# A two-layer decoder on one core: the second stage's projection split among the first score blocks, and the previous sample's last normalisation placed between the first maxima

## The chip, the cores and the metric

The kernel runs on one core of one Trainium2 chip. The metric is the device time of one launch in microseconds (us). TensorE does matmuls into PSUM (eight banks of 128 partitions x 512 float32 values, called `PS` in the kernel), VectorE, ScalarE and GpSimd do the elementwise work, and SyncE issues the DMAs. Each engine takes its instructions in program order, and engines wait for each other by semaphores.

## The reference, cut to what matters

Input x is 16 samples of 256 tokens x 256 values. Six sublayers follow one another, each with a residual and a layer norm: a fast/slow memory attention, a windowed attention, **a mixture of two encoder layers**, a causal attention, a gated matrix memory, and a mixture of 34 small MLPs. The change touches the third, the second stage of the kernel. For each sample two of four experts are chosen, and each is a whole encoder layer:

```python
qkv = x @ iw.T + ib
q, k, v = jnp.split(qkv, 3, axis=-1)                 # 16 heads of 16
scores = jnp.einsum('bhqd,bhkd->bhqk', q, k) / scale
attn = jax.nn.softmax(scores, axis=-1)
o = jnp.einsum('bhqk,bhkd->bhqd', attn, v)...
o = o @ ow.T + ob
x = _layernorm(x + o, n1w, n1b)
ff = jax.nn.relu(x @ l1w.T + l1b) @ l2w.T + l2b
return _layernorm(x + ff, n2w, n2b)
```

The sublayer's result is the gate-weighted sum of the two experts' results; it is added to x and normalised once more.

## The kernel before, in words

Each engine runs four phases: `phase1` (sublayers 1 and 2, eight pairs of samples), `phase2` (sublayer 3, sixteen samples), `phase3` and `phase4`. The attention code (`pe_attention`, `act_attention`, `dve_attention`) is shared by phases 1 and 2.

In phase 2 an iteration `it` is one sample, and its two experts `e` = 0, 1 take the place of a pair of samples. The order of work on each engine is written out by hand.

**TensorE** (`pe_phase2`): the body calls `pe_attention`, a loop over i = 0 to 21. Step i computes `scores(i)` (two heads, queries on the partitions, for the row maxima; only for i below 16) into banks 0 and 1 or 2 and 3 by turns, and from i = LAG = 6 on `scores_t(i-6)`, the same scores with keys on the partitions, from which the maxima are subtracted by a matmul. `scores(p)` waits for the maximum of p-2. `turn_max(0)` at i = 5 transposes the split maxima of the first four blocks; `scores_t(0)` needs them as `maxT`. Every second step runs `values`. Then come the output projection, the up-projection (L1113) and the down-projection (L1124) of both experts, `two["y2"]` telling that an expert's is done. The function `beside(i)` puts other work in the loop: at i = 0 the whole Q and K projection of the next sample, `project_qk(it + 1)` (L1056, 32 matmul instructions in the profile), then the wait for this sample's stacked operands `stacked_loaded` and for `two["var"](it-1, 4)`; at i = 2 `turn(it - 1)`, the transposes of the previous sample's final result y.

**VectorE** (`dve_phase2`): the body runs `dve_attention`: for p = 0 to 15 a maximum over 128x1024 scores (L391); after each fourth one the split of the maxima into two float32r parts (L402, L403); `copy_max` (L381) takes the turned maxima to `maxT`. Later come `residual` (L1208 and the statistics L437 to L442), `norm` (L446, L1216, L1217), the ReLUs, and at the end of the body, per expert, `residual` and `norm` of the second layer norm, then the gate-weighted sum (L1247, L1250), its statistics, and the last normalisation into `y`. GpSimd computes 1/sqrt (`pool_rstd`, L453) between statistics and normalisation.

**ScalarE** evacuates the next sample's Q and K (L1151) once `two["qk"]` says so, makes their high parts (L330, L332), and then evacuates the turned y; the rest of its body is the exponentials (L360), the evacuations and half of the ReLUs. **GpSimd** makes the low parts of Q and K (L1272, four instructions of 128x512, in `low(it + 1)`), then `xb` (L1281, two), and later the 1/sqrt values. **SyncE** stores the high and low parts to DRAM and loads them back as `stacked_q` and `stacked_k`, once the last `scores_t` is done; it loads weights of the chosen experts and stores the previous result.

Of the kernel before, what the change touches and what calls it, by code (L numbers as in the profile page):

```python
# [13 lines left out]
P = 128  # L14
# [47 lines left out]
def build(nc, d, out):  # L62
    with ExitStack() as ctx:
# [89 lines left out]

        def rows_of(j):

            return slice(64 * j, 64 * j + 64)
# [10 lines left out]
        def pe_attention(pe, it, a, mask, win, project_out, early_out, stacking=True, beside=None, between=None):  # L167
# [23 lines left out]
            def scores(p):  # L191

                s, g, base = p // BLOCKS, p % BLOCKS, 2 * (p % 2)
# [69 lines left out]
            def turn_out(s):  # L263
# [3 lines left out]
                for qt in range(2):  # L267
                    for g in range(4):
                        last = pe.transpose(PS[:, qt, g * P:(g + 1) * P],
                                            out_of(s, g)[:, qt * P:(qt + 1) * P], identity[:, :])  # L270
                last.then_inc(a["outturned"].sem, 1)

            def turn_normed(s):
# [3 lines left out]
                pe_turn(pe, o, 2, 2, 2 * s).then_inc(a["oturned"].sem, 1)  # L277
# [62 lines left out]
        def act_attention(act, it, a, win, scale=1.0, stacking=True, low=None):  # L340
# [14 lines left out]
            for n in range(UNITS):  # L355
# [7 lines left out]
                if n == 2 * (HEAD_PAIRS + 3 - LAG) + 1:  # L363
                    act.wait_ge(*a["oturned"](it, 1))
                    act_turned(act, oT, 2, 2, 0).then_inc(a["oT"].sem, 1)
            keep_out(QUADS - 1)
            act.wait_ge(*a["oturned"](it, 2))
            act_turned(act, oT, 2, 2, 2).then_inc(a["oT"].sem, 1)

        def dve_attention(dve, it, a, win, between=None, stacking=True):  # L370
# [16 lines left out]
            for p in range(HEAD_PAIRS):  # L387
                h = 2 * (p % BLOCKS)
                dve.wait_ge(*a["scores"](it, p + 1))
                src = PS[:, 2 * (p % 2):2 * (p % 2) + 2, :].rearrange("p b (q k) -> p (b q) k", q=2)[:, :, 0:win]  # L390
# [14 lines left out]
                if p % BATCH_PAIRS == 1 and b > 0:  # L405
                    copy_max(b - 1)
            copy_max(BATCHES - 1)
            for s in range(2):
                dve.wait_ge(*a["outturned"](it, s + 1))
                heads = PS[:, 0:2, :].rearrange("p q (h e) -> p q h e", e=32)  # L410
# [547 lines left out]
        QK_BANK, V_BANK = (4, 6), (5, 6)  # L958
# [89 lines left out]
        def pe_phase2(pe):  # L1048
            def project_qk(it):

                pe.wait_ge(*in2(it, 16))
                pe.wait_ge(*loaded2["qkv"](it, 32))
                for e in range(2):
                    for blk in range(4):
                        for ki in range(KT):
                            last = pe.matmul(PS[:, QK_BANK[e] + blk // 2, (blk % 2) * SEQ:(blk % 2 + 1) * SEQ],  # L1056
                                      w_qkv[:, e, ki * 768 + blk * P:ki * 768 + (blk + 1) * P], xT[:, ki, 0:SEQ],
                                      start=(ki == 0), stop=(ki == 1))
                    last.then_inc(two["qk"].sem, 1)
# [10 lines left out]
            def body(it, first, final):  # L1070
                def beside(i):
                    if i == 0:
                        if first:
                            pe.wait_ge(*att2["input"](it, 1))
                        if not final:
                            project_qk(it + 1)
                        pe.wait_ge(*stacked_loaded(it, 16 * 12))
                        if not first:
                            pe.wait_ge(*two["var"](it - 1, 4))
                    if i == 2:  # L1080
# [13 lines left out]
                def project_out(e):  # L1094
                    if e == 0:
                        pe.wait_ge(*loaded2["out"](it, 32))
                    for t in range(2 * e, 2 * e + 2):
                        for ki in range(KT):
                            last = pe.matmul(PS[:, 3 + e, (t % 2) * DIM:(t % 2 + 1) * DIM], oT[:, ki, tokens(t)],
# [19 lines left out]
                for e in range(2):  # L1119
                    pe.wait_ge(*two["h_act"](it, 2 * (e + 1)))  # L1120
                    pe.wait_ge(*two["h_dve"](it, 2 * (e + 1)))
                    for tt in range(2):
                        for ki in range(FB):
                            last = pe.matmul(PS[:, e, tt * DIM:(tt + 1) * DIM], hidden2(e, ki)[:, tokens(tt)],  # L1124
# [3 lines left out]
            def turn(it):  # L1128
                pe.wait_ge(*two["x3"](it, 1))
                pe_turn(pe, y, 4, 2).then_inc(two["x3turned"].sem, 1)  # L1130

            project_qk(0)
# [9 lines left out]
        def act_phase2(act):  # L1142
            def project(it, first):

                bias0 = 2 * 768 + DIM
                for e in range(2):
                    act.wait_ge(*two["qk"](it, e + 1))
                    for dst, n in ((qT, 0), (kT, 1)):
                        for blk in range(KT):
                            col = bias0 + 2 * n + blk  # L1150
                            last = act.activation(dst[:, blk, e * SEQ:(e + 1) * SEQ],  # L1151
                                                  PS[:, QK_BANK[e] + n, blk * SEQ:(blk + 1) * SEQ], ACT.Identity,
# [6 lines left out]
            def turned(it):  # L1159
                act.wait_ge(*two["x3turned"](it, 1))  # L1160
                act.wait_ge(*stored2(it, 0))
                act_turned(act, yT, 4, 2).then_inc(two["x3T"].sem, 1)
# [26 lines left out]
        def dve_phase2(dve):  # L1189
# [13 lines left out]
            def body(it, final):  # L1203
                restart(dve, dve_chain)

                def residual(e, bank):

                    link(dve, dve_chain, dve.tensor_tensor(  # L1208
                        halves(rr, e), PS[:, bank, :].rearrange("p (t f) -> p t f", t=2), halves(xb, e), ALU.add))
                    dve_stats(dve, rr, two["var"], 2, 2 * e)  # L1210

                def norm(e, k, w, start):

                    dve.wait_ge(*two["rstd"](it, k))
# [988 lines left out]
```

## Time and profile before

| | |
|---|---|
| median of 3 runs | 4623.94 us (4618.0, 4623.94, 4623.95) |
| the profiled execution, its own time | 4619.48 us |
| its span in the profile | 4617.7 us |
| TensorE busy | 3780.1 us (82%) |
| VectorE busy | 2417.0 us (52%) |
| ScalarE busy | 1396.9 us (30%) |
| GpSimd busy | 722.1 us (16%) |
| mean granted TensorE clock | 0.862 of full speed |

The span runs from the first to the last instruction; the execution's own time is 1.8 us longer. The clock is given as a share of 2.4 GHz, so that 0.50 is 1.2 GHz and 1.00 is 2.4 GHz. Phase 2 begins at about 1127 us and ends at about 2614 us of the span.

### The profile page before, as it was taken

Reading aid. Unit: us, or ns where it says so; the run is one execution under the profiler, and the core shown is the slowest. Engines: PE = TensorE matmul, PEld = TensorE weight load, DVE = VectorE, ACT = ScalarE, POOL = GpSimd, SP = SyncE. Lnnn points to the kernel's source line nnn. Section 1 sums busy time; section 2 is a strip of 40 time slices with the busy share of each in tenths; the row PEclk is TensorE's granted clock in tenths of the full one; section 3 lists DMA queues with packets and bytes.
Section 4 is the critical chain, followed back from the end, with each engine's and each line's share of the span. In section 5 each row is a group of like instructions: output and inputs, shape, how many; then the busy total and the mean of one; then the engine's idle time right before and its main releaser. Section 6 shows DMA issues by size and latency. Waiting matters only on the chain.

```text
span 4617.7 us, 66174 instructions
## 1 busy us (share of the span) xinstructions
PE 3780.1 (82%) x23936; PEld 2992.3 (65%) x23936; DVE 2417.0 (52%) x5229; ACT 1396.9 (30%) x2627; POOL 722.1 (16%) x598
## 2 busy tenths in 40 slices
PE   5777777776688888898898777777759999999995
PEld 3555655555466666676676555555548888888884
DVE  4554555553365556556556344545455555555556
ACT  1333232233234333323432222222223333333331
POOL 0000000000011111111111000000013333333332
PEclk8888888888798998998998866666669999999997
DMA  2000000002665765666575100110030000000001
GB/s 76 10 24 24 18 20 24 24 10 95 119 192 137 153 184 164 144 181 175 134 172 158 37 28 28 41 37 28 29 101 11 14 10 14 10 14 10 14 7 37
DMA packets 143667, 312.43 MB, mean 68 GB/s; under 512 B 19514, under 2 KB 65594, under 8 KB 135362
## 3 DMA queue, kind: packets, MB, share of 16 engines
q1 hardware_dynamic: 143554, 310.73, 24.9%
q8 instruction: 94, 1.54, 0.1%
q14 instruction: 19, 0.16, 0.0%
HBM read 247.22 MB, written 63.47 MB: 67 GB/s over the span
## 4 chain that ended last, share of the span: by engine, by line
issue 66%; PE 26%; POOL 6%; DVE 1%; DMA 1%; SPq 1%; ACT 0%; POOLq 0%; DVEq 0%; ACTq 0%
PE PS L1870 16%; PE PS L1881 8%; POOL rstd L453 1%; POOL k_low L1272 1%; POOL xb L1289 1%; POOL xb L1281 1%; POOL q_low L1272 1%; POOL hvar L1785 1%; POOL xb L928 0%; PE PS L1113 0%; PE PS L1124 0%; SPq L562 0%; PE PS L249 0%; PE PS L1056 0%; DVE neg_max L391 0%
## 5 line engine op out<-in xcount | busy, mean ns | idle before, releaser
L391 DVE TENSOR_REDUCE neg_max<-PS 128x4 f32<-128x1024 f32 (+1 forms) x384 | 429.3, 1132 | 246.9 <-PE PS L203 245.8
L360 ACT ACTIVATE prob<-PS 128x512 f32<-128x512 f32 (+1 forms) x768 | 389.8, 560 | 364.4 <-PE PS L231 363.2
L453 POOL TENSOR_TENSOR rstd<-var_eps,minus_half 128x2 f32<-128x2 f32 (+1 forms) x136 | 103.8, 764 | 2505.7 <-DVE var_eps L442 2505.7
L1952 DVE SCALAR_TENSOR_TENSOR acc<-PS,route,acc 128x256 f32<-128x256 f32 x1088 | 451.3, 477 | 52.3 <-PE PS L1881 47.4
L1993 POOL TENSOR_TENSOR h_low<-hidden_t,h_high 128x512 fp32r<-128x512 f32 x272 | 352.6, 1296 | 735.9 <-ACT h_high L1918 735.9
L1870 PE MATMUL PS<-x_high,w_high 128*128 128x512 f32 x1088 | 427.8, 393 | 26.4 <-DVEq L1971 26.4
L1870 PE MATMUL PS<-x_low,w_high 128*128 128x512 f32 x1088 | 427.5, 393 | 0.0
L1870 PE MATMUL PS<-x_high,w_low 128*128 128x512 f32 x1088 | 424.1, 390 | 0.0
L1943 DVE TENSOR_TENSOR hidden_t<-silu_g,PS 128x512 f32<-128x512 f32 x272 | 187.3, 689 | 435.6 <-ACT silu_g L1916 435.6
L1916 ACT ACTIVATE silu_g<-PS 128x512 f32<-128x512 f32 x272 | 162.8, 599 | 554.0 <-PE PS L1870 554.0
L1881 PE MATMUL PS<-w_high,h_low 128*128 128x256 f32 x1088 | 307.9, 283 | 0.0
L1881 PE MATMUL PS<-w_low,h_high 128*128 128x256 f32 x1088 | 307.8, 283 | 0.0
L1881 PE MATMUL PS<-w_high,h_high 128*128 128x256 f32 x1088 | 306.5, 282 | 0.6 <-POOL h_low L1993 0.6
L1113 PE MATMUL PS<-xnT,w_up 128*128 128x256 f32 x1024 | 229.6, 382 | 22.0 <-ACT xnT L429 22.0
L1870 PEld LDWEIGHTS PS<-x_high,w_high 128*128 128x128 f32 x1088 | 206.0, 189 | 62.3 <-issue 26.5
L203 PE MATMUL PS<-stacked_k,stacked_q 64*128 64x256 f32 (+1 forms) x1536 | 220.2, 374 | 31.9 <-DVE neg_max L391 29.6
L1918 ACT ACTIVATE h_high<-hidden_t 128x512 fp32r<-128x512 f32 x272 | 172.0, 632 | 216.1 <-DVE hidden_t L1943 216.1
L1870 PEld LDWEIGHTS PS<-x_high,w_low 128*128 128x128 f32 x1088 | 205.0, 188 | 44.8
L1113 PEld LDWEIGHTS PS<-xnT,w_up 128*128 128x128 f32 x1024 | 191.9, 190 | 54.4 <-ACT xnT L429 29.6
L1870 PEld LDWEIGHTS PS<-x_low,w_high 128*128 128x128 f32 x1088 | 206.0, 189 | 32.5
L1124 PE MATMUL PS<-w_down,prob 128*128 128x256 f32 x1024 | 223.6, 379 | 0.0
L203 PEld LDWEIGHTS PS<-stacked_k,stacked_q 64*128 64x128 f32 x1536 | 150.3, 230 | 109.8 <-DVE neg_max L391 53.8
(320 smaller groups left out, 7009.8 us busy)
## 6 DMA issues: line engine op xcount, KB each, us to landing
w_down<-in_f_down SPq DMA_DIRECT2D x32, 1408.0 KB, 9.5
w_up<-in_f_up SPq DMA_DIRECT2D x32, 1028.0 KB, 10.7
w_qkv<-in_f_qkv SPq DMA_DIRECT2D x32, 898.0 KB, 12.4
w_out<-in_f_out SPq DMA_DIRECT2D x32, 640.0 KB, 14.4
stacked_q<-scratch_q_high SPq DMA_DIRECT2D x64, 256.0 KB, 8.3
stacked_k<-scratch_k_high SPq DMA_DIRECT2D x64, 256.0 KB, 16.6
w_expert<-in_experts SPq DMA_DIRECT2D x34, 384.0 KB, 3.0
cT<-in_ctxT SPq DMA_DIRECT2D x16, 512.0 KB, 4.8
```

Source lines behind the costliest of these rows:

```text
L203: last = pe.matmul(PS[:, base + j, slot_of(qt)], stacked_q[rows_of(j), g, s * SEQ + qt * P:s * SEQ + (qt + 1) * P], stacked_k[rows_of(j), ...
L360: act.activation(prob[:, n % PROBS, :, 0:win], src, ACT.Exp, scale=scale).then_inc(a["exp"].sem, 1)
L391: dve.tensor_reduce(neg_max[:, h:h + 2, :].rearrange("p h q -> p (h q)"), src, AX.X, ALU.max, negate=True).then_inc(a["max"].sem, 1)
L1113: last = pe.matmul(PS[:, 4 * e + blk // 2, (blk % 2) * SEQ:(blk % 2 + 1) * SEQ], w_up[:, e, ki * DFF + blk * P:ki * DFF + (blk + 1) * P], ...
L1124: last = pe.matmul(PS[:, e, tt * DIM:(tt + 1) * DIM], hidden2(e, ki)[:, tokens(tt)], w_down[:, e, ki * DIM:(ki + 1) * DIM], start=(ki == 0 ...
L1870: last = pe.matmul(PS[:, 2 * (n % 2) + m, :], w[:, j, col:col + INNER], x_half[:, ki, g * TOK:(g + 1) * TOK], start=(ki == 0 and k == 0), ...
L1881: last = pe.matmul(PS[:, 4 + 2 * (n % 2) + t // 2, (t % 2) * DIM:(t % 2 + 1) * DIM], h_half[:, n % SLOTS, tokens(t)], w[:, j, 2 * KT * INN ...
L1916: act.activation(silu_g[:, n % 2, :], PS[:, 2 * (n % 2), :], ACT.Silu).then_inc(four["silu"].sem, 1)
L1918: act.activation(h_high[:, n % SLOTS, :], hidden_t[:, n % 2, :], ACT.Copy).then_inc(four["high"].sem, 1)
L1943: dve.tensor_tensor(hidden_t[:, n % 2, :], silu_g[:, n % 2, :], PS[:, 2 * (n % 2) + 1, :], ALU.mult)\
L1952: last = dve.scalar_tensor_tensor(out=acc[:, tile, :], in0=PS[:, 4 + 2 * (n % 2) + t // 2, (t % 2) * DIM:(t % 2 + 1) * DIM], scalar=route4 ...
L1993: pool.tensor_tensor(h_low[:, n % SLOTS, :], hidden_t[:, n % 2, :], h_high[:, n % SLOTS, :].bitcast(F32), ALU.subtract).then_inc(four["low ...
```

## The change

The work is the same; its order and the banks of PSUM differ.

- Blocks of scores with even p now use banks 2 and 3, with odd p banks 0 and 1 (`score_bank`), in both phases that share the attention code; `turn_out` and `turn_normed` swap their banks too.
- `project_qk(it, e)` does one expert. Half 0 stands at i = 2, half 1 at i = 3, each ahead of that step's scores, in banks (5, 6) and (7, 4). The waits that guard the banks of the down-projection, `two["var"](it-1, 3)` and `(it-1, 4)`, stand at i = 1 and i = 3.
- `turn(it - 1)` and the wait for the next sample's `input` move from i = 2 to i = 5.
- On VectorE the body ends with the second layer norm of expert 0. `second_residual(it-1, 1)` opens the next body ahead of the first maximum; `second_norm(it-1, 1)`, `combine(it-1)` and `last_norm(it-1)` stand behind the maxima of p = 0, 1 and 2.
- The output projection uses banks (1, 4) in place of (3, 4), the down-projection (0, 4) in place of (0, 1), and the turned y bank 5 in place of 4. Bodies 0 and 15 of VectorE are written out apart from the loop.

```diff
+        def score_bank(p):
+            return 2 * ((p + 1) % 2)
...
-                s, g, base = p // BLOCKS, p % BLOCKS, 2 * (p % 2)
+                s, g, base = p // BLOCKS, p % BLOCKS, score_bank(p)
...
+                if beside is not None:
+                    beside(p)
             copy_max(BATCHES - 1)
...
-        QK_BANK, V_BANK = (4, 6), (5, 6)
+        QK_BANK, V_BANK = ((5, 6), (7, 4)), (5, 6)
+        OUT_BANK, DOWN_BANK, X3_BANK = (1, 4), (0, 4), 5
...
+            def project_qk(it, e):
+
+                if e == 0:
+                    pe.wait_ge(*in2(it, 16))
+                    pe.wait_ge(*loaded2["qkv"](it, 32))
+                for blk in range(4):
+                    for ki in range(KT):
+                        last = pe.matmul(PS[:, QK_BANK[e][blk // 2], (blk % 2) * SEQ:(blk % 2 + 1) * SEQ],
...
                 def beside(i):
                     if i == 0:
-                        if first:
+                        pe.wait_ge(*stacked_loaded(it, 16 * 12))
+                    if i == 1 and not first:
+                        pe.wait_ge(*two["var"](it - 1, 3))
+                    if i in (2, 3) and not final:
+                        if i == 2 and first:
                             pe.wait_ge(*att2["input"](it, 1))
-                        if not final:
-                            project_qk(it + 1)
-                        pe.wait_ge(*stacked_loaded(it, 16 * 12))
-                        if not first:
+                        if i == 3 and not first:
                             pe.wait_ge(*two["var"](it - 1, 4))
-                    if i == 2:
+                        project_qk(it + 1, i - 2)
+                    if i == LAG - 1:
                         if not final:
                             pe.wait_ge(*att2["input"](it + 1, 1))
...
+            def second_residual(it, e):
+                dve.wait_ge(*two["y2"](it, e + 1))
+                dve.wait_ge(*two["xpb"](it, e + 1))
+                residual(e, DOWN_BANK[e])
+
+            def second_norm(it, e):
+                link(dve, dve_chain, norm(it, e, 3 + e, w_down, FB * DIM + DIM))
...
+            def body(it, first, final):
+                restart(dve, dve_chain)
+
+                def beside(p):
+                    if not first and p < 3:
+                        (second_norm, combine, last_norm)[p](*((it - 1, 1) if p == 0 else (it - 1,)))
...
+                if not first:
+                    second_residual(it - 1, 1)
+                dve_attention(dve, it, att2, SEQ, first_residual, False, beside)
...
+                second_residual(it, 0)
+                second_norm(it, 0)
+
             evacuate_values(0, (2, 3))
...
+            body(0, True, False)
+            with dve.Fori(1, BATCH - 1) as it:
+                body(it, False, False)
+            body(BATCH - 1, False, True)
+            second_residual(BATCH - 1, 1)
+            second_norm(BATCH - 1, 1)
+            combine(BATCH - 1)
+            last_norm(BATCH - 1)
```

## Rows read from the trace of the kernel before

**Rows 1.** Windows, one sample: length; busy PE, PEld, DVE, ACT, POOL; clock; DMA.
```profile
1806.35:1895.10 88.75, 78.63 (x526) 59.61 (x525) 50.10 (x94) 31.51 (x65) 13.46 (x13) 0.90 0.63 155
```

**Rows 2.** Timeline, TensorE at one seam: start, us, engine, line, operation.
```profile
1794.63 13.98 PE L1124 MATMUL PS<-w_down,prob 128*128 128x256 f32 x64
1808.45 7.07 PE L1056 MATMUL PS<-xT,w_qkv 128*128 128x256 f32 x32
1815.45 0.73 PE L203 MATMUL PS<-stacked_k,stacked_q 64*128 64x256 f32 x8
...
1827.30 0.79 PE L222 MATMUL PS<-maxT,pick_head 64*128 64x512 f32 x2 [0.67 <-DVE maxT L381]
```

**Rows 3.** Timeline, VectorE, same seam; in brackets idle time, releaser.
```profile
1808.70 0.69 DVE L1208 TENSOR_TENSOR rr<-PS,xb 128x512 f32<-128x512 f32 x1 [1.98 <-PE PS L1124]
...
1811.48 0.73 DVE L446 TENSOR_SCALAR xn<-rr,mv,rstd 128x256 f32<-128x256 f32 x2 [0.81 <-POOL rstd L453]
...
1813.80 0.75 DVE L1247 SCALAR_TENSOR_TENSOR rr<-xn,gate_weight,x 128x512 f32<-128x512 f32 x1
...
1817.62 0.73 DVE L446 TENSOR_SCALAR y<-rr,mv,rstd 128x256 f32<-128x256 f32 x2 [0.91 <-POOL rstd L453]
1818.32 4.62 DVE L391 TENSOR_REDUCE neg_max<-PS 128x4 f32<-128x1024 f32 x4
1822.97 0.45 DVE L402 CAST max_split<-neg_max 128x32 fp32r<-128x32 f32 x1
1823.45 1.20 DVE L403 TENSOR_TENSOR max_split<-neg_max,max_split 128x32 fp32r<-128x32 f32 x1
...
1826.84 0.41 DVE L381 CAST maxT<-PS 128x256 fp32r<-128x256 f32 x1
```

**Rows 4.** Timeline of SyncE's queue, the last loads of the stacked operands.
```profile
1772.39 0.90 SPq L1000 DMA_DIRECT2D stacked_k<-scratch_k_low  x2
```

**Rows 5.** DMA issues of the same stretch; last number: median us to landing.
```profile
stacked_k<-scratch_k_low SPq DMA_DIRECT2D x2, 256.0 KB, 20.4
```

**Rows 6.** Timeline of ScalarE at the same seam.
```profile
1815.55 0.84 ACT L1151 ACTIVATE qT<-PS,w_qkv 128x256 f32<-128x256 f32 x2 [1.88 <-PE PS L1056]
```

**Rows 7.** Timeline of GpSimd at the same seam.
```profile
1816.79 0.70 POOL L453 TENSOR_TENSOR rstd<-var_eps,minus_half 128x2 f32<-128x2 f32 x1 [5.35 <-DVE var_eps L442]
1818.38 1.29 POOL L1272 TENSOR_TENSOR q_low<-qT,q_high 128x512 fp32r<-128x512 f32 x1 [0.89 <-ACT k_high L332]
...
1823.34 2.48 POOL L1281 TENSOR_TENSOR xb<-x,w_out 128x512 f32<-128x512 f32 x2
```

**Rows 8.** Timeline, VectorE: before the up-projection, and at the last seam.
```profile
1869.79 1.67 DVE L446 TENSOR_SCALAR xn<-rr,mv,rstd 128x256 f32<-128x256 f32 x2 [0.82 <-POOL rstd L453]
...
2533.12 0.19 DVE L403 TENSOR_TENSOR max_split<-neg_max,max_split 128x32 fp32r<-128x32 f32 x1
```

**Rows 9.** Timeline of TensorE in samples 0 and 1.
```profile
1190.24 9.09 PE L1056 MATMUL PS<-xT,w_qkv 128*128 128x256 f32 x32 [41.51 <-DMA w_qkv<-in_f_qkv]
...
1296.45 0.79 PE L222 MATMUL PS<-maxT,pick_head 64*128 64x512 f32 x2 [0.67 <-DVE maxT L381]
```

**Rows 10.** Timeline of VectorE in sample 0, the first turned maxima.
```profile
1208.25 0.41 DVE L381 CAST maxT<-PS 128x256 fp32r<-128x256 f32 x1
```

**Rows 11.** Windows of 1 us; behind the busy times, the granted clock.
```profile
1818.00:1819.00 1.00, 0.50 (x4) 0.43 (x4) 1.00 (x3) 1.00 (x3) 0.62 (x1) 0.91 0.83 315
...
1835.00:1836.00 1.00, 1.00 (x8) 0.66 (x6) 1.00 (x1) 0.16 (x1) 0.00 (x0) 0.55 0.00 0
...
1300.00:1301.00 1.00, 0.74 (x12) 0.54 (x14) 0.94 (x1) 0.72 (x2) 0.00 (x0) 1.00 1.05 406
```

**Rows 12.** Timeline, VectorE, first gate-weighted sum, samples 0, 1, 7.
```profile
1282.97 0.75 DVE L1247 SCALAR_TENSOR_TENSOR rr<-xn,gate_weight,x 128x512 f32<-128x512 f32 x1
...
1369.97 0.75 DVE L1247 SCALAR_TENSOR_TENSOR rr<-xn,gate_weight,x 128x512 f32<-128x512 f32 x1
...
1902.57 0.75 DVE L1247 SCALAR_TENSOR_TENSOR rr<-xn,gate_weight,x 128x512 f32<-128x512 f32 x1
```

More of the change, by code:

```diff
@@ L1048, in pe_phase2 @@
         def pe_phase2(pe):
[L1049 to L1059, printed above, removed]
+            def project_qk(it, e):
[5 more added lines that the diff above has]
+                        last = pe.matmul(PS[:, QK_BANK[e][blk // 2], (blk % 2) * SEQ:(blk % 2 + 1) * SEQ],
+                                  w_qkv[:, e, ki * 768 + blk * P:ki * 768 + (blk + 1) * P], xT[:, ki, 0:SEQ],
+                                  start=(ki == 0), stop=(ki == 1))
+                last.then_inc(two["qk"].sem, 1)
             def project_v(e, bank):
@@ L1129, in turn @@
                 pe.wait_ge(*two["x3"](it, 1))
-                pe_turn(pe, y, 4, 2).then_inc(two["x3turned"].sem, 1)
-            project_qk(0)
+                pe_turn(pe, y, X3_BANK, 2).then_inc(two["x3turned"].sem, 1)
+            for e in range(2):
+                project_qk(0, e)
             for e in range(2):
@@ L1161, in turned @@
                 act.wait_ge(*stored2(it, 0))
-                act_turned(act, yT, 4, 2).then_inc(two["x3T"].sem, 1)
+                act_turned(act, yT, X3_BANK, 2).then_inc(two["x3T"].sem, 1)
             def body(it, first, final):
@@ L1201, in dve_phase2, with residual @@
             row = lambda w, e, start: w[:, e, start:start + DIM].unsqueeze(1).to_broadcast([P, 2, DIM])
[L1203 to L1217 removed]
+            def residual(e, bank):
+                link(dve, dve_chain, dve.tensor_tensor(
+                    halves(rr, e), PS[:, bank, :].rearrange("p (t f) -> p t f", t=2), halves(xb, e), ALU.add))
+                dve_stats(dve, rr, two["var"], 2, 2 * e)
@@ new lines, in norm @@
+            def norm(it, e, k, w, start):
+                dve.wait_ge(*two["rstd"](it, k))
+                link(dve, dve_chain, dve_normalise(dve, xn, rr, 2, 2 * e))
+                link(dve, dve_chain, dve.tensor_tensor(halves(xn, e), halves(xn, e), row(w, e, start), ALU.mult))
+                return dve.tensor_tensor(halves(xn, e), halves(xn, e), row(w, e, start + DIM), ALU.add)
+            def second_residual(it, e):
+                dve.wait_ge(*two["y2"](it, e + 1))
+                dve.wait_ge(*two["xpb"](it, e + 1))
+                residual(e, DOWN_BANK[e])
```

66 lines of the change are left out of this document (28 added, 38 removed).

## The prediction

> **What bounds the kernel now.** I read the page first for the shares, then the windows view for one sample of the second stage, then the timelines of the engines across the seam between two samples. The windows view shows that a sample takes 88.75 us, of which TensorE is busy 78.6 [rows 1]. The rest is lost in the seam. The reader is to follow it on TensorE: the down-projection of sample 6 ends at 1808.6 (start 1794.63 + 13.98), the next sample's projection fills 1808.45 to 1815.5, two score blocks 0.7 us more, and then TensorE is mostly waiting until `scores_t(0)` at 1827.30, which VectorE's `maxT` releases [rows 2]. So the seam is 1827.30 - 1808.6 = 18.7 us long, and the projection's 7 us lie inside it. The rest of the sample, 88.75 - 18.7 = 70.05 us, runs from `scores_t(0)` to the end of the down-projection; the change leaves its order as it is.
>
> Within the seam VectorE sets the end. The timeline of VectorE shows it: from the residual at 1808.70 to `copy_max` at 1826.84 it has nearly no idle time but the two waits for GpSimd's 1/sqrt, 0.81 and 0.91 us [rows 3]. The projection hides under this chain, and so does everything of ScalarE.
>
> **What the change costs and gives, in the fourteen seams with a projection.** No instruction is removed or added. Sums run on the clock of rows 3, from the residual at 1808.70.
>
> *VectorE's chain.* Residual, statistics and variance end at 1811.48 - 0.81 = 1810.67. Six maxima run without a break: four take 4.62, and the two between L403's end at 1824.65 and `copy_max` at 1826.84 about 2.2, so I count 1.13 from the start of one to the next instruction. The norm with its two affine steps takes 13.80 - 11.48 = 2.32. The gated sum with its statistics takes 17.62 - 0.91 - 13.80 = 2.91 [rows 3]. New order: 1810.67, maximum 0 to 1811.80, norm to 1814.12, maximum 1 to 1815.25, gated sum to 1818.16, maximum 2 to 1819.29, then the last normalisation. Both 1/sqrt waits are gone: the first is covered by maximum 0 (GpSimd has the value at 1811.48), the second (0.7 on GpSimd [rows 7]) by maximum 2. That is 0.81 + 0.91 = 1.7 us given back, before contention.
>
> *TensorE.* `scores(0)` and `scores(1)` start at once, 0.7 [rows 2]; half 0 takes 3.5 (7.0/2), to 1812.65; `scores(2)` 0.35; half 1 to 1816.5; `scores(3)`. All are ready ahead of maxima 0 to 3 (1810.7, 1814.1, 1818.2, 1820 or later), so the projection stays hidden; uncovered it would cost up to 7. The halves end 1.0 later than the projection did (1816.5 against 1815.45). The new turn of y waits for y ahead of `scores(5)`, and that block waits for maximum 3, which VectorE runs after y anyway: 0. The wait for the stacked operands comes 6.8 earlier, but they were issued by 1773.3 and the last land some 20.4 later, at 1794, 14 us ahead [rows 4, 5]: 0. Each other wait guards a bank that was read by 1811: 0. The bank numbers alone cost nothing, and the same in the first stage, whose waits stay the same.
>
> *ScalarE and GpSimd.* ScalarE's last four evacuations begin at 1815.55 with the projection's end [rows 6], so now 1.0 later; it is idle otherwise, and `xb`, the stores and the loads behind have tens of us. But GpSimd's `q_low`, 1818.38 before, now starts at 1819.4 and its six instructions (four of `low`, two of `xb`) of 1.24 each, (23.34 - 18.38)/4, run to 1826.9 [rows 7]. Here lies the doubtful part.
>
> *VectorE against GpSimd.* While GpSimd is at these, VectorE's small instructions between SBUF buffers stop: L403 took 1.20 in the seam, 0.19 in the last seam, where `low` is absent, and the two-part normalisation took 1.67 beside a GpSimd instruction, 0.73 alone [rows 3, 8]. The maxima, which read PSUM, kept their 1.13. So what stops waits for the end of a whole GpSimd instruction. Before, only the split (L402, L403: 22.97 to 24.6) met GpSimd. Now the last normalisation, at 1819.3, starts 0.1 ahead of `q_low`. I take it that its first half (0.37) runs and its second waits for `q_low`'s end at about 1820.8, so y is done at 1821.1 in place of 1820.0. Maximum 3 ends at 1822.3; the split catches the boundary of a GpSimd instruction near 1822.4 with its first part and the next with its second, near 1823.8; maxima 4 and 5 (2.27) bring `copy_max` to 1826.2. Before it was 1826.84: the seam is 0.6 shorter. Both ends: with no stop of the normalisation, the split ends near 1822.6 and the seam is 1.9 shorter; with both halves stopped it is 0.5 longer.
>
> The Trainium skill (SBUF — State Buffer, "Who interferes with whom") says that VectorE and GpSimd share one pair of ports under an exclusive lock, so that the loser stands for the whole instruction of the other, and that issue order decides who loses. The trace agrees, by L403's 1.20 for 0.19. By the page's words it can be either engine that loses, which is rivals 2 and 4 below.
>
> *The clock.* In the long idle part TensorE's granted clock falls to 1.2 GHz, at 1818.8 (0.91 of that window), and is back at 1835.9 (0.55), 8.6 us after `scores_t(0)` at 1827.30. In sample 1 `scores_t(0)` came at 1296.45 and full clock at 1300.0, 3.55 after [rows 2, 9, 11]. From gated sum to gated sum sample 1 took 1369.97 - 1282.97 = 87.00, sample 7 1902.57 - 1813.80 = 88.77 [rows 3, 12]. So 5.05 us more at the low level in work that TensorE bounds costs 1.77. TensorE still idles from 1816.9 to the end of the seam but for short pieces, so the clock still falls; when it returns is not in the change's hands. Samples 2 to 6 took (1813.80 - 1369.97)/5 = 88.77 each, so nearly all are of the long kind before. If the seam gets shorter the return won't stay at this place, and I take a third of the samples to be of the short kind: 0.6 a sample. Ends: 0 (all long) and 1.8.
>
> *Sample 0.* Before, TensorE waited 41.5 us for the weights, ran the projection from 1190.24 to 1199.3, and then began the scores [rows 9]. The weights came last there, so the stacked operands were in place. Now two score blocks and maxima go ahead of it and a third between its halves; only maximum 3 is left behind its end, at 1200.0, then the split, 0.4 (`low` comes 2.9 behind the projection's end, as 1818.38 stands to 1815.45, so at 1202.6), and two maxima: `copy_max` at 1203.9, before 1208.25 [rows 10]. That is 4.3 once.
>
> *Last seam.* No projection, no `low`: 1.7 less one stop of the split behind `xb`: 0.7.
>
> *Sum.* 14 x (0.6 + 0.6) + 4.3 + 0.7 = 21.8 us off the profiled execution's 4619.48: 4597.7. That execution lay 4.5 below the median of the runs, 4623.94, so the median comes out between 4598 and 4602; I say 4600.
>
> **The rivals.**
>
> 1. *The seam's gain is eaten (no change, 0.26).* Both halves of the normalisation stop at GpSimd, or the return of the clock stays at its place, so that a seam shorter by some tenths only lengthens the part at the low level. For it: samples 2 to 6 took 88.77 on the mean and sample 7 88.77 again, as if the return of the clock paced them. Against it: sample 1 took 87.00, so the pace is no fixed one, and 0.6 is a shift of size. Then only samples 0 and 15 give something: 5 off, 4614 to 4619.
> 2. *GpSimd yields (faster by more, 0.17).* `q_low` comes a few tenths later, or VectorE's second half is first. Seam 1.9 shorter, clock return 0.8: 14 x 2.7 + 5 = 43 off, 4577 to 4581.
> 3. *Forecast (0.42)*, 4590 to 4608 of its own.
> 4. *Slower (0.12).* The port decides against VectorE at each instruction: both halves of the normalisation and both parts of the split wait for one of 1.24 each. That is 5.0 of stops against 1.25 before (22.97 to 24.65 less the 0.4 of the work itself), 3.7 more, less the 1.7 given back: 2.0 a seam, 14 x 2.0 - 5 = 23 on the other side, 4643. With three stops it is 0.8 a seam, 4626; so it decides from the fourth.
> 5. Anything else, 0.03, of either sign.
>
> By the Trainium skill's exclusive lock (the same section) either 2 or 4 would come out, 4579 or 4643, by who issues first.
>
> **How the numbers follow.** A measurement of this kernel tells 0.2% (9 us) from no change. Faster: the forecast, rival 2 and a little of rival 1's lower edge: 0.61. Within: 0.27. Slower: 0.12. The range reaches from rival 2's time to somewhat above the median of before, 4577 to 4626; it leaves out rival 4's far part and some below.
>
> **What would show it.** Right: the first L446 of the last normalisation follows L391 without idle time; L1056 in two groups of 16 with L203 between; L203 following L1124; `copy_max` 17.5 after the residual where it was 18.1. L446 of y near 1.8 in place of 0.73 confirms the stop. Sample periods that vary between 86 and 88.7 confirm the clock's part; periods all of 88.75 confirm rival 1. The prediction is wrong if PE idles ahead of L203 at a seam's start for the stacked operands, if a maximum waits for a half of the projection, or if the split takes over 2.5.

## The result, and the profile after

| | before | after |
|---|---|---|
| median | 4622.77 us (4 runs, 4618.0 to 4623.95) | 4581.19 us (4 runs, 4579.85 to 4581.73) |
| ratio, 95% interval | 1 | 0.9911 (0.9898 to 0.9924) |
| profiled execution, its span | 4617.7 us | 4579.9 us |
| mean granted TensorE clock | 0.862 | 0.870 |

The kernel became 41.6 us faster, inside the range of 4577 to 4626 but outside the forecast's own 4590 to 4608. The profiled spans differ by 37.8 us. The forecast was 4600, 23 us below the kernel before, so the gain is nearly twice the predicted one, and the time is that of rival 2 (4577 to 4581).

The windows view of the changed kernel, each window from one sample's first `scores_t` matmul to the next one's, answers to [rows 1]: length; busy PE, PEld, DVE, ACT, POOL; clock; DMA.

```profile
1720.71:1806.35 85.64, 76.78 (x525) 58.17 (x525) 49.50 (x94) 31.48 (x65) 13.47 (x14) 0.94 0.67 169
1806.35:1893.07 86.72, 77.72 (x525) 58.66 (x525) 49.69 (x94) 31.41 (x65) 13.48 (x14) 0.93 0.66 166
1893.07:1979.50 86.43, 77.25 (x525) 58.34 (x525) 49.50 (x94) 31.40 (x65) 13.47 (x14) 0.93 0.67 168
1979.50:2065.44 85.94, 76.93 (x524) 58.26 (x524) 49.48 (x94) 31.40 (x65) 13.50 (x14) 0.94 0.65 167
```

Samples took 88.75 us each before; now they go round a cycle of four lengths with a mean of 86.18. TensorE is busy for less time too (77.2 on the mean of the four, for 78.6): the same instructions ran for less time at the low clock.

The timeline of TensorE at the seam of samples 6 and 7 answers to [rows 2]:

```profile
1787.74 2.11 PE L1133 MATMUL PS<-w_down,prob 128*128 128x256 f32 x9
1789.78 0.74 PE L207 MATMUL PS<-stacked_k,stacked_q 64*128 64x256 f32 x8
1790.45 3.72 PE L1063 MATMUL PS<-xT,w_qkv 128*128 128x256 f32 x16
1794.10 0.50 PE L207 MATMUL PS<-stacked_k,stacked_q 64*128 64x256 f32 x4
1794.54 3.72 PE L1063 MATMUL PS<-xT,w_qkv 128*128 128x256 f32 x16
...
1806.35 0.79 PE L226 MATMUL PS<-maxT,pick_head 64*128 64x512 f32 x2 [0.67 <-DVE maxT L385]
```

The first scores follow the down-projection without idle time, and the projection stands in two groups of 16. From the end of the down-projection, 1787.74 + 2.11 = 1789.85, to 1806.35 the seam is 16.50 us long, where it was 18.69. It is 16.50 in all fourteen seams that hold a projection. From 1806.35 on the sample's order is the old one, and the end comes, as before, from VectorE's `maxT` (0.67 us of idle time, released by L385).

The timeline of VectorE, same seam, answers to [rows 3]:

```profile
1789.88 0.69 DVE L1215 TENSOR_TENSOR rr<-PS,xb 128x512 f32<-128x512 f32 x1 [1.93 <-PE PS L1133]
...
1791.78 1.22 DVE L395 TENSOR_REDUCE neg_max<-PS 128x4 f32<-128x1024 f32 x1
1792.92 0.73 DVE L452 TENSOR_SCALAR xn<-rr,mv,rstd 128x256 f32<-128x256 f32 x2
...
1796.37 0.74 DVE L1237 SCALAR_TENSOR_TENSOR rr<-xn,gate_weight,x 128x512 f32<-128x512 f32 x1
...
1800.35 0.73 DVE L452 TENSOR_SCALAR y<-rr,mv,rstd 128x256 f32<-128x256 f32 x2
1801.00 1.22 DVE L395 TENSOR_REDUCE neg_max<-PS 128x4 f32<-128x1024 f32 x1
1802.25 0.19 DVE L406 CAST max_split<-neg_max 128x32 fp32r<-128x32 f32 x1
1802.47 1.23 DVE L407 TENSOR_TENSOR max_split<-neg_max,max_split 128x32 fp32r<-128x32 f32 x1
1803.62 2.34 DVE L395 TENSOR_REDUCE neg_max<-PS 128x4 f32<-128x1024 f32 x2
1805.89 0.41 DVE L385 CAST maxT<-PS 128x256 fp32r<-128x256 f32 x1
```

The two waits for 1/sqrt have no bracket any more: a maximum lies in each. From the residual to `copy_max` it is 16.01 us, where it was 18.14. The last normalisation took 0.73, the time that it takes alone: it wasn't stopped. Only L407 still shows a stop, 1.23.

Timelines of ScalarE and GpSimd answer to [rows 6, 7]:

```profile
1798.30 0.84 ACT L1161 ACTIVATE qT<-PS,w_qkv 128x256 f32<-128x256 f32 x2 [2.52 <-PE PS L1063]
```

```profile
1801.12 1.28 POOL L1302 TENSOR_TENSOR q_low<-qT,q_high 128x512 fp32r<-128x512 f32 x1 [1.06 <-ACT k_high L336]
```

`q_low` began at 1801.12, when the normalisation (1800.35 + 0.73 = 1801.08) had just ended. The forecast had it 0.1 us behind the normalisation's start; it came 0.77 behind.

Windows of 1 us answer to [rows 11]; the clock is the last number but two:

```profile
1801.00:1802.00 1.00, 0.77 (x4) 0.42 (x4) 1.00 (x2) 1.00 (x3) 0.88 (x1) 0.78 0.99 383
...
1814.00:1815.00 1.00, 1.00 (x7) 0.68 (x6) 0.97 (x1) 0.11 (x1) 0.00 (x0) 0.50 0.83 322
1815.00:1816.00 1.00, 0.84 (x8) 0.37 (x7) 0.80 (x3) 0.97 (x2) 0.00 (x0) 0.89 0.07 25
```

The clock still falls, during 1801 to 1802, and is back during 1815 to 1816, 8.86 us after `scores_t(0)`. In the three samples behind this one it is back after 7.48, 6.38 and 5.77 us.

Sample 0 answers to [rows 9, 10] on VectorE: `copy_max` 4.37 us earlier.

```profile
1203.88 0.41 DVE L385 CAST maxT<-PS 128x256 fp32r<-128x256 f32 x1
```

**Where the 37.8 us came from.** Up to the first `scores_t`: 4.4, of which 0.6 is no work of the change (the weights of sample 0 landed 0.6 us earlier in this execution: its projection began at 1189.64 and not at 1190.24). From there to the first one of sample 15, 1327.3 us before and 1291.3 after: 36.0, of which 14 seams gave 14 x 2.19 = 30.7, the last seam, 16.32 long for 17.36, gave 1.0, and the clock the other 4.3, or 0.3 a sample. Behind that point the changed kernel was 2.6 us longer, in stages that the change leaves as they are; from the last down-projection to the end the thirteen traces of this case run from 2013.8 to 2017.9 us (2013.9 and 2016.9 in these two), so that is no more than their scatter. The first stage, whose banks changed too, kept its length: its last matmuls (L700, in the changed kernel L706) stand at 1125.72 and 1125.45 us.

### The profile page after: what moved, and what is told of

Read it like the earlier page. It is cut to its first block, busy times and chain, and to the rows that moved or that the text cites. A ratio compares the mean times of both kernels' runs of the same rounds, so it can differ in the third digit from the quotient of the medians.

```text
span 4579.9 us, 66164 instructions
## 1 busy us (share of the span) xinstructions
PE 3762.2 (82%) x23936; PEld 2976.5 (65%) x23936; DVE 2409.2 (53%) x5229; ACT 1394.9 (30%) x2627; POOL 721.6 (16%) x598
## 4 chain that ended last, share of the span: by engine, by line
issue 64%; PE 28%; POOL 5%; DVE 1%; DMA 1%; SPq 1%; ACT 0%; POOLq 0%; DVEq 0%; ACTq 0%
PE PS L1900 16%; PE PS L1911 8%; POOL rstd L459 1%; POOL k_low L1302 1%; POOL xb L1319 1%; POOL xb L1311 1%; POOL q_low L1302 1%; PE PS L1122 1%; PE PS L1133 1%; POOL hvar L1815 1%; POOL xb L934 0%; PE PS L253 0%; PE PS L226 0%; SPq L568 0%; DVE neg_max L395 0%
## 5 line engine op out<-in xcount | busy, mean ns | idle before, releaser
L207 PE MATMUL PS<-stacked_k,stacked_q 64*128 64x256 f32 (+1 forms) x1536 | 204.3, 351 | 81.7 <-DVE neg_max L395 47.5
L207 PEld LDWEIGHTS PS<-stacked_k,stacked_q 64*128 64x128 f32 x1536 | 139.4, 212 | 155.8 <-issue 85.1
```

The lines of the kernel that those rows point to most:

```text
L207: last = pe.matmul(PS[:, base + j, slot_of(qt)], stacked_q[rows_of(j), g, s * SEQ + qt * P:s * SEQ + (qt + 1) * P], stacked_k[rows_of(j), ...
```

## The experiments

Kernels 1 to 4 ran on one chip (the kernel before: 4623.12 us there), 7 to 10 on another (4634.54), and 5, 6 and 11 together in a third series (4633.26). So they are compared by their ratios to the kernel before, and by seams and sample lengths in their traces. The ratios of 5 to 11 flatter them: the kernel before was 11 us slower on the second chip and 10 in the third series than on the first, and the changed kernel was not run there. By its ratio experiment 8 is 22 us faster than the change, by its trace 11.5 in the second stage. Where the two differ, the seams and sample lengths decide. "Period" is the distance from one sample's first `scores_t` to the next.

**1. TensorE's part alone.** VectorE keeps its old order.

```diff
-                dve_attention(dve, it, att2, SEQ, first_residual, False, beside)
+                dve_attention(dve, it, att2, SEQ, first_residual, False)
...
+                for e in range(2):
+                    second_residual(it, e)
+                    second_norm(it, e)
+                combine(it)
+                last_norm(it)
```

> TensorE as in the changed kernel (projection in two halves behind the first two score blocks, same banks), VectorE in its old order (second layer norm, gated sum and last normalisation all ahead of maximum 0). If VectorE's chain alone sets the seam's end, both 1/sqrt waits are back, the seam is 18.7 us again and a sample takes 88.75; only sample 0 keeps its 4 us: 4614 to 4620. If TensorE's new order makes the gain, the seam stays near 16.5 and the time near 4581.

Measured 4654.99 us, ratio 1.0064 (1.0047 to 1.0081): slower. Both expectations missed. TensorE's timeline, and then VectorE's:

```profile
1824.62 3.72 PE L1063 MATMUL PS<-xT,w_qkv 128*128 128x256 f32 x16
1835.00 0.80 PE L207 MATMUL PS<-stacked_k,stacked_q 64*128 64x256 f32 x4 [6.65 <-DVE neg_max L395]
1835.73 5.43 PE L1063 MATMUL PS<-xT,w_qkv 128*128 128x256 f32 x16
```

```profile
1833.72 3.48 DVE L395 TENSOR_REDUCE neg_max<-PS 128x4 f32<-128x1024 f32 x3
1841.63 1.22 DVE L395 TENSOR_REDUCE neg_max<-PS 128x4 f32<-128x1024 f32 x1 [4.43 <-PE PS L207]
```

The second half stands behind `scores(2)`, which needs the first maximum, and in the old order VectorE reaches it only when the end of the sample is done. TensorE idles 6.65 us, runs the half at the low clock (5.43 for 3.72), and the fourth maximum waits 4.43 for the scores behind it. The seam was 21.9 to 22.9 us, where 18.7 or 16.5 were expected.

**2. VectorE's part alone.** TensorE runs the whole projection ahead of the first scores, as before.

```diff
                     if i == 0:
...
+                        if not final:
+                            project_qk(it + 1, 0)
...
+                            project_qk(it + 1, 1)
+                        pe.wait_ge(*stacked_loaded(it, 16 * 12))
```

> VectorE as in the changed kernel (a maximum ahead of each part of the previous sample's end), TensorE with both halves of the projection ahead of the first score block, as before the change. If the two parts need each other: maximum 0 can't start before 7.4 us into the seam and 14.1 us of VectorE's chain stand behind it, so the seam is 21.5 to 22 us, 3 longer than before, and the time 4655 to 4670. If the order on VectorE alone makes the gain: 4581 to 4600.

Measured 4703.55 us, ratio 1.0172 (1.0155 to 1.0189), seam 24.6. VectorE's timeline, and then GpSimd's:

```profile
1755.71 1.23 DVE L395 TENSOR_REDUCE neg_max<-PS 128x4 f32<-128x1024 f32 x1 [5.38 <-PE PS L207]
...
1764.29 2.37 DVE L452 TENSOR_SCALAR y<-rr,mv,rstd 128x256 f32<-128x256 f32 x2
1766.58 1.21 DVE L395 TENSOR_REDUCE neg_max<-PS 128x4 f32<-128x1024 f32 x1
1767.82 1.24 DVE L406 CAST max_split<-neg_max 128x32 fp32r<-128x32 f32 x1
1769.10 1.20 DVE L407 TENSOR_TENSOR max_split<-neg_max,max_split 128x32 fp32r<-128x32 f32 x1
```

```profile
1763.96 1.27 POOL L1302 TENSOR_TENSOR q_low<-qT,q_high 128x512 fp32r<-128x512 f32 x1
1765.20 1.31 POOL L1302 TENSOR_TENSOR k_low<-kT,k_high 128x512 fp32r<-128x512 f32 x1
```

The first maximum waits 5.38 for its scores: the projection is uncovered. It also shifts the normalisation behind `q_low`'s start, and all four small parts stop: 2.37 for 0.73, 1.24 and 1.20 for 0.19 each. That is rival 4's mechanism, whole: 3.7 us more than the four parts take alone, where the two parts of the split had 1.27 too much in the kernel before. The maximum between them (1.21), which reads PSUM, isn't touched. With the changed kernel's seam of 16.50 the wait of 5.38 and 2.66 us more of stops (3.70 for its 1.04) give 24.5. The mechanism was expected, the size was not: 21.5 to 22 us left the added stops out, and 4655 to 4670 us was missed by 34. So each half of the change by itself makes the kernel slower, and both together make it faster.

**3. The changed kernel with two more maxima** at the end of VectorE's chain; their results aren't used, so this adds work.

```diff
+                if not stacking and p == 5:
+                    for m in range(2):
+                        dve.tensor_reduce(spare[:, 4 * m:4 * m + 4], src, AX.X, ALU.max, negate=True)
```

> The changed kernel with maximum 5 of each sample taken twice more into a buffer that nothing reads: 2.27 us more in VectorE's chain of each seam. If the seam's length is all that the change moved, the seam is 18.8 again, samples take 88.75 or a little more, and the time is 4615 to 4625. If part of the gain lies elsewhere (another engine, the clock for a reason of its own), it is 4590 to 4612.

Measured 4625.58 us, ratio 1.0006 (0.9997 to 1.0016). That is 0.6 above the expected 4615 to 4625. The seam was 18.72, that of the kernel before to 0.03. The windows view:

```profile
1827.86:1916.51 88.65, 77.37 (x525) 58.53 (x525) 51.77 (x96) 31.41 (x65) 13.40 (x13) 0.92 0.66 162
```

With the old seam length the old period is back, 88.65 for 88.75, and so is the old time. What the change gives in the second stage's body it gives through the seam's length.

**4. The kernel before with one copy more** (0.33 us) ahead of `copy_max`; its result isn't used.

```diff
+                if not stacking and b == 0:
+                    dve.tensor_copy(spare[:, 8:264], PS[:, 7, SEQ:2 * SEQ])
```

> The kernel before with the first copy of the turned maxima made twice, the first time into a buffer that nothing reads: 0.33 us more in VectorE's chain of each seam. If the return of the clock paces the samples of the kernel before, the seam grows from 18.7 to 19.0 and yet the samples still take 88.75, with full clock 7.6 us behind the seam's end in place of 8.6: the span grows by less than 1 us. If nothing paces them, they take 89.1 and the span grows by 5 us.

One run, 4627.61 us. That is 8.1 above the profiled execution of the kernel before, but only 1.5 of it lie between the first `scores_t` of samples 1 and 15, so the periods have to tell. The seam grew to 18.97. The windows view, an early and a late sample:

```profile
1387.77:1476.75 88.98, 78.64 (x526) 59.61 (x526) 50.39 (x95) 31.52 (x65) 13.41 (x13) 0.90 0.65 163
...
2365.26:2454.01 88.75, 77.29 (x524) 58.75 (x525) 50.20 (x95) 31.44 (x65) 13.41 (x13) 0.92 0.61 163
```

The periods start at 88.98, are 88.90 in the middle and come down to 88.75, the value without the copy, in sample 13, while the mean clock of a sample rises from 0.90 to 0.92. A longer seam was paid for in part by less time at 1.2 GHz: full clock is back 8.49 us behind `scores_t(0)` in sample 2 and 7.21 in sample 13. From the first `scores_t` of sample 1 to that of sample 15 it was 1240.98 us, for 1239.52 in the kernel before: 1.5 us where fourteen copies are 4. That is between the two expectations and nearer to pacing: as rival 1 had it, an earlier return of the clock took back most of an addition. It rests on one execution.

**5. The kernel before with GpSimd's `low` held back** until `maxT` is done.

```diff
+                    pool.wait_ge(*att2["maxT"](it, 1))
```

> The kernel before, with GpSimd held back until the first transposition of its second maxima has been done, so that q_low no longer stops VectorE's split of the maxima. Both theories expect the seam (end of the down-projection to the first matmul with maxT) to fall from 18.69 us by the stop, about 1.0 us, to 17.6 to 17.8. Theory A (the return of TensorE's clock paces the samples of the kernel before at 88.75 us): what the seam gives is lost in longer stretches at the low clock, periods stay between 88.6 and 88.8, and the ratio to the kernel before is 0.999 to 1.000. Theory B (a shorter seam counts in full in every sample): 14 x 1.0 = 14 us, periods of 87.7, ratio 0.9965 to 0.9975.

Measured 4600.85 us, ratio 0.9934 (0.9919 to 0.9949), which is 30 us and below both expectations; its trace shows 21.3 of them between the first `scores_t` of samples 0 and 15. Against savings there was no pacing. The windows view:

```profile
1820.27:1907.01 86.74, 77.06 (x524) 58.83 (x524) 50.48 (x94) 31.44 (x65) 13.50 (x13) 0.93 0.66 166
1907.01:1994.36 87.35, 78.70 (x525) 59.86 (x526) 50.60 (x94) 31.52 (x65) 13.51 (x13) 0.91 0.65 167
```

The seam was 17.42, 1.27 less (both L402 and L403 took 0.18 and 0.19), and the periods alternate, 1.49 less on the mean over samples 1 to 14. Theory A fell. Theory B's mechanism held: a seam counts in full, and the clock gave more on top: 20.8 us over these periods, 13 of which hold a shortened seam (16.5 us), so 0.3 a sample.

**6. The changed kernel with one copy more**, the edit of experiment 4.

> The changed kernel with one copy of 0.33 us more at the end of VectorE's chain of every seam; the copy's result isn't used. The seam goes from 16.50 to 16.8 us. Theory B (a seam counts in full): periods 86.18 + 0.33 = 86.5 us on the mean, 5 us in all, ratio to the kernel before 0.9910 + 0.0011 = 0.992. Theory A (the clock's return paces the samples): the changed kernel's periods are not equal as those of the kernel before are, but run in a cycle of four, so it isn't held at one value; the mean moves by anything from nothing to about 0.45 us, ratio 0.991 to 0.9925. A difference of less than 2 us would speak for pacing here too.

Measured 4585.98 us, ratio 0.990 (0.9885 to 0.9916), which can't be told from the change's 0.9911. Seam 16.80. Over samples 1 to 14 the sum was 1207.95 us, for 1205.33: 2.6 where fourteen copies are 4. That lies between the theories and decides nothing.

**7. The last normalisation one maximum later.**

```diff
-                    if not first and p < 3:
-                        (second_norm, combine, last_norm)[p](*((it - 1, 1) if p == 0 else (it - 1,)))
+                    if not first and p in (0, 1, 3):
+                        (second_norm, combine, None, last_norm)[p](*((it - 1, 1) if p == 0 else (it - 1,)))
```

> The changed kernel with the previous sample's last normalisation behind maximum 3 and its split, not behind maximum 2, so that it starts when GpSimd's low parts are running. If a VectorE instruction between SBUF buffers stands until a whole GpSimd instruction ends, its two halves take about 2.4 us in place of 0.73, and the seam grows by about 2.5 us to 19: time 4612 to 4622. If the two engines only share the port, it grows by less than 0.5: 4581 to 4588.

Measured 4634.13 us, ratio 1.0000 (0.999 to 1.001), seam 20.02 to 20.08: 3.5 us more than the change for one place in the order, and the whole gain is gone. The halves stopped as expected, but 19 us were expected for the seam. VectorE's timeline, and then GpSimd's:

```profile
1823.75 0.82 DVE L406 CAST max_split<-neg_max 128x32 fp32r<-128x32 f32 x1
1824.61 1.22 DVE L407 TENSOR_TENSOR max_split<-neg_max,max_split 128x32 fp32r<-128x32 f32 x1
1825.75 2.70 DVE L452 TENSOR_SCALAR y<-rr,mv,rstd 128x256 f32<-128x256 f32 x2
```

```profile
1823.26 1.27 POOL L1302 TENSOR_TENSOR q_low<-qT,q_high 128x512 fp32r<-128x512 f32 x1 [1.05 <-ACT k_high L336]
1824.49 1.28 POOL L1302 TENSOR_TENSOR k_low<-kT,k_high 128x512 fp32r<-128x512 f32 x1
```

Here the split comes first and the normalisation follows it into the same row of GpSimd instructions: 2.70 for 0.73, and 0.82 for 0.19. `scores(5)`, which stands behind the turn of y, comes later as well, and the last maximum ahead of `copy_max` waits 0.87 for it. These three make up the difference: 1.97 + 0.63 + 0.87 = 3.47.

**8. The changed kernel with `low` held back**, the edit of experiment 5.

> The changed kernel, but GpSimd makes the low parts of the next sample's Q and K only once the first turned maxima are copied (maxT). If the split of the first four maxima (L407, 1.23 us where it takes 0.19 alone) is the one stop left in the seam, the seam is 15.4 to 15.5 instead of 16.5, and the time 4562 to 4567. If GpSimd, now busy behind the seam, stops the second split instead and that one is on the path, 4577 to 4590.

Measured 4569.39 us, ratio 0.9863 (0.9847 to 0.9879): faster than the change, and 2.4 us above the first of the two expectations. VectorE's timeline, then the windows view:

```profile
1797.64 0.18 DVE L406 CAST max_split<-neg_max 128x32 fp32r<-128x32 f32 x1
1797.85 0.19 DVE L407 TENSOR_TENSOR max_split<-neg_max,max_split 128x32 fp32r<-128x32 f32 x1
...
1803.64 1.06 DVE L406 CAST max_split<-neg_max 128x32 fp32r<-128x32 f32 x1
```

```profile
1800.70:1886.10 85.40, 77.14 (x524) 58.36 (x524) 50.28 (x94) 31.41 (x65) 13.47 (x13) 0.94 0.68 168
```

The seam is 15.46, 1.04 less: the price of the one stop that the change left. The stop moved to the second split, behind the seam. The periods are 85.38 to 85.44 in samples 2 to 13, 0.78 below the change's mean; a quarter of the seam's gain went into longer stretches at the low clock (7.4 to 8.2 us behind the seam, for 7.1 on the mean).

**9. The changed kernel with 12 matmuls more in each seam**, which keep TensorE busy while it waits. Their product is not read; they add work.

```diff
+                def filler(n):
+                    for _ in range(n):
+                        pe.matmul(PS[:, 6, :], identity16[:, :], causal_mask[:, :, :].rearrange("p t k -> p (t k)"),
+                                  start=True, stop=True)
...
+                    if i == LAG - 2 and not first:
...
+                        filler(7)
...
+                            filler(3)
...
+                        filler(2)
```

> The changed kernel with twelve matmuls of 128x512 in each seam that write a bank nobody reads (7 ahead of scores(4), 3 behind the turn of y, 2 ahead of scores(6)), and one more semaphore for the evacuated bank. They fill TensorE's idle time. If that idle time is what lowers the clock, it stays at 2.4 GHz through the seam; 7.1 us at the low level behind the seam cost 0.35 each, so a sample takes 83.7 in place of 86.2 and the time is 4540 to 4550. If the clock falls all the same, or the fillers delay the score blocks, it is 4580 to 4595.

Measured 4570.15 us, ratio 0.9857 (0.984 to 0.9873); the expected 4540 to 4550 us are a ratio of 0.982 to 0.984, so it missed, and so did the 4580 to 4595 of the other case. The seam was 16.50 as in the change. The windows view:

```profile
1720.89:1804.71 83.82, 76.19 (x537) 57.16 (x538) 49.36 (x94) 31.33 (x65) 13.53 (x14) 1.00 0.69 173
1804.71:1890.81 86.10, 78.93 (x536) 58.83 (x537) 49.51 (x94) 31.41 (x65) 13.47 (x14) 0.96 0.64 166
```

Only each third sample stayed at 2.4 GHz. Those show the price of the low clock at an equal seam: 86.18 - 83.82 = 2.36 us a sample. In the others the clock fell all the same, later.

**10. The kernel before with such matmuls.**

> The kernel before with fillers of the same kind in its seam (5 ahead of the turn of y, 2 each at steps 3, 4, 5 and 3 at step 6). If the idle time lowers the clock, a sample takes 88.75 - 8.6 x 0.35 = 85.7 and the time is 4575 to 4585: as much as the whole change gave, by the clock alone. If the clock falls all the same: 4620 to 4630.

Measured 4629.47 us, ratio 0.9988 (0.9979 to 0.9998). The first part of the split took up to 2.94 us, and ten of the fourteen seams were 20.2 long. In those ten seams seam and clock moved at once. The other four stayed at 18.70, and the samples that end in them took 86.89 to 87.19 us, 1.6 to 1.9 less than 88.75, with full clock back 3.6 to 5.4 us behind their `scores_t(0)`. So the matmuls did give clock back here too, and the longer seams lost it again. VectorE's line of such a long seam, and then GpSimd's:

```profile
1822.01 2.94 DVE L402 CAST max_split<-neg_max 128x32 fp32r<-128x32 f32 x1
```

```profile
1822.41 2.50 POOL L1289 TENSOR_TENSOR xb<-x,w_out 128x512 f32<-128x512 f32 x2
```

The part began 0.45 us ahead of the end of a GpSimd instruction, and stood through the two of `xb` as well. In the four other seams it began as close to that end and took 0.46 to 0.48. No run shows what decides between the two.

**11. Both edits on the changed kernel**: `low` held back and the 12 matmuls.

> The changed kernel with both edits: GpSimd held back as in the kernel with the later low halves, and 12 matmuls more in each seam that keep TensorE busy and whose result nobody reads. Seam 15.5 us. Theory A (the clock's return paces the samples): the seam's 1.04 us and the part of the clock that the fillers give back overlap, and the periods are between 84.5 and 85.4, ratio to the kernel before 0.983 to 0.986. Theory B (the gains add): ratio 0.9857 of the one with fillers alone, less 14 x 1.04 = 14.6 us or 0.0032, so 0.9825. If the clock no longer falls in any sample, the period is 83.8 - 1.0 = 82.8 and the ratio 0.975.

Measured 4537.92 us (5 runs, 4532.7 to 4543.72), ratio 0.9799 (0.9784 to 0.9813): by the ratios 1.1% faster than the change (0.8% by the trace, 38 us) and 2% faster than before, and between theory B and the case in which the clock never falls. The periods say the same: 83.47 on the mean of samples 1 to 14, where theory B gives 85.39 - 1.04 = 84.35 from experiment 9's. The windows view:

```profile
1790.54:1873.40 82.86, 76.19 (x536) 57.18 (x536) 49.75 (x94) 31.34 (x65) 13.52 (x13) 1.00 0.68 174
...
2288.80:2373.89 85.09, 78.92 (x537) 58.85 (x538) 49.89 (x94) 31.43 (x65) 13.53 (x13) 0.96 0.65 170
```

Nine of the fifteen periods are 82.84 to 82.88, at a mean clock of 1.00; two are 83.9, and four 84.6 to 85.1. At the same seam, 15.46, experiment 8 took 85.40: the low clock costs 2.5 us a sample there. With the seam shorter by 1.04 the same number of matmuls keeps the clock up in most samples instead of each third. From the first `scores_t` to that of sample 15 it took 1253.2 us, where the change takes 1291.3: 38 us less, for 11.5 by `low` alone and 10.0 by the matmuls alone. The two edits gave more together than the sum of their parts.

## Why the prediction was right, and what it mis-sized

The direction, the mechanism of the gain and the range held. The sum, 21.8 us, came out at 37.8 in the profile. The forecast's own 4590 to 4608 missed; the range held because it reached down to rival 2's time, which had a chance of 0.17.

- *VectorE's chain.* Right. Both waits for 1/sqrt are gone, 1.7 us; the chain reached the last normalisation 10.47 us behind the residual, where the sum had 10.6.
- *TensorE.* The projection stayed hidden, as said, and experiment 2 shows the price without cover: 5.4 us of wait on the first maximum, where the prediction had "up to 7". The stacked operands held up nothing in the fourteen seams. The prediction gave no price for TensorE's new order without VectorE's; experiments 1 and 2 show that each needs the other.
- *VectorE against GpSimd* is the step that was mis-sized: 0.6 us a seam was forecast, 2.19 measured, 14 x 1.6 = 22 us. The forecast let the second half of the last normalisation stop behind `q_low`, on a lead of 0.1 us between two sums. The real lead was 0.77 us, the whole of the 0.73 that the normalisation takes. Three small errors made it. The halves of the projection took 3.65 each for my 3.5, and `scores(2)` 0.44 for 0.35. The first scores started 0.10 ahead of the residual, where I had carried over the 0.25 of the projection. Together these put ScalarE's evacuation 8.42 us behind the residual in place of 7.85. VectorE was 0.13 quicker than its sum. So it was rival 2's case ("`q_low` comes a few tenths later"), whose price of 1.9 a seam was right to 0.3. The sign that was to confirm the stop, L446 of y near 1.8 us, did not come: it took 0.73. What a stop would have cost is real: experiment 2 shows it with `q_low` 0.33 us ahead of the normalisation, experiment 7 with the normalisation in the middle of the row.
- The Trainium skill (SBUF — State Buffer, "Who interferes with whom") speaks of an exclusive lock. Most rows agree: each small part that began while GpSimd's row ran ended just behind the end of one of its instructions (0.03 to 0.06 us for the parts of the split, 0.15 for the halves of the normalisation), so that a part of the split took 0.19 to 1.27 us by how far that end was; where the row hadn't begun, none was stopped. Experiment 10 goes further than one instruction: there a part stood 2.88 to 2.94 us, through two more that were issued after it.
- *The clock.* 0.6 a sample was forecast, and the trace gives 0.3: before, it came back some 8.6 us behind `scores_t(0)` from sample 2 on, now after 5.8 to 8.9. No sample was of the short kind (3.55 us) of which the forecast had a third, so that its 0.6 rested on a mix that did not come about. The slope of 0.35 us per us at the low level held: the longest and the shortest of the cycle, 86.72 and 85.64, are 1.08 apart, for 3.09 us more of it. That the return would not stay at one place was right, and rival 1, that it would eat the gain, fell: the change itself and experiment 5 show a saving paid in full, though 4, in one run, shows an addition mostly swallowed.
- *Sample 0* 4.4 for 4.3, of which 0.6 is the weights' earlier landing, so 3.8 by the order. *Last seam* 1.0 for 0.7. Both near enough.
- In sum: 14 x 2.19 + 4.3 + 4.4 + 1.0 = 40.4, less the 2.6 us of the later stages, is the 37.8 measured.
- *Rival 4* did not come about, but it is one place away in the order (experiment 7). Its price was wrong: the 5.0 of stops held the 1.1 that the four parts take by themselves, while the 1.25 of the kernel before did not. Four stopped parts cost 3.70 us over their own time in experiment 2 and 3.63 in experiment 7, which is 2.4 more than before; less the 1.7 given back, that is 0.7 a seam, and 4629 in place of 4643.

What stays open: why the periods settle at single values or short cycles. The runs show that they do (88.75, 85.40, two values in experiment 5, three in 9, four in the change). The traces give one hint: where the clock comes back 7.4 to 8.4 us behind `scores_t(0)`, the place hardly matters. In experiment 8 it moved from 8.24 to 7.47 over samples 2 to 13 with the periods within 0.06, in experiment 3 from 7.61 to 8.36 with the periods within 0.10. Nearer in it does matter: in the change 6.38 and 5.77 are 0.30 us apart in the period. No experiment explains the values.

## What to carry to other kernels

Before forecasting a collision on a lead of a tenth of a microsecond, sum both chains to the same origin with the durations of the pieces as they will stand; if the lead is smaller than the sum's error, give both outcomes nearly equal weight. Interleaving two engines is one change, not two: the order of the scores on TensorE and of the maxima on VectorE have to match, and either alone made this kernel slower, by 32 and 80 us. Where a small VectorE operation on the critical path meets a row of GpSimd instructions, hold the row back until the path is through: one wait gave 1.04 us a seam here.

## What the runs showed of the hardware that was not expected

- Periods drift back to a value, or go round a few. A seam 0.3 us longer made them 88.98 us at first and 88.75, the old value, eleven samples later (one run), and a seam 1.3 us shorter took 1.5 off; the mean clock of a sample moved with it between 0.90 and 0.93.
- The low clock costs 2.4 to 2.5 us a sample at equal seams (83.82 for 86.18, 82.86 for 85.40). Twelve matmuls of no use in a wait gave that back in a third of the samples with a seam of 16.50, and in most of them with one of 15.46.
- Each instruction of an operation can be stopped anew: a normalisation issued in two parts took 2.37 and 2.70 us for 0.73, while maxima that read PSUM kept 1.21 to 1.23 throughout. One stop can also last through three GpSimd instructions: 2.94 us for the 0.19 of a split's part (experiment 10).
